# Crossed gram blocks by DMA, and a new order for masks, exponentials and w_low in a gated delta-rule kernel

**Profile.** One profiled execution on the slowest core, in us unless ns is written; L12 is line 12 of the kernel. 1 busy time (PEld: TensorE's weight loads), 2 busy tenths in 40 slices (PEclk: granted clock), 3 DMA queues, 4 the chain that ended last, 5 costly groups with the idle time before them and its releaser, 6 DMA issues.

```text
span 652.4 us, 15567 instructions
## 1 busy us (share of the span) xinstructions
PE 595.6 (91%) x5073; PEld 490.3 (75%) x5073; DVE 551.9 (85%) x2056; ACT 442.6 (68%) x1510; POOL 322.7 (49%) x408
## 2 busy tenths in 40 slices
PE   6667899999989999999899999998999886999996
PEld 6555768776968787769687868696878663999995
DVE  2988989999999999999999999999999975555554
ACT  3434759796867697868676978686779695462331
POOL 2536282846472728374727293737272822143332
PEclk9668999999999999999999999999999997999999
DMA  7250100030111010201110101010000220000000
GB/s 241 101 98 5 62 1 34 2 82 1 35 34 35 32 33 3 80 4 33 34 47 20 34 3 34 1 34 9 26 8 29 92 103 0 2 1 2 17 18 33
DMA packets 11951, 23.85 MB, mean 37 GB/s; under 512 B 2144, under 2 KB 5600, under 8 KB 11488
## 3 DMA queue, kind: packets, MB, share of 16 engines
q1 hardware_dynamic: 11872, 22.87, 12.1%
HBM read 21.75 MB, written 1.11 MB: 35 GB/s over the span
## 4 chain that ended last, share of the span: by engine, by line
PE 67%; DVE 14%; issue 7%; ACT 7%; POOL 3%; DMA 0%; SPq 0%; POOLq 0%; DVEq 0%; ACTq 0%
PE bank L491 8%; PE bank L726 6%; PE bank L510 6%; PE bank L808 6%; PE bank L712 5%; PE bank L740 4%; DVE conv L1239 3%; PE bank L824 3%; PE bank L733 3%; ACT bank L997 2%; PE bank L621 2%; PE bank L689 2%; PE bank L702 2%; PE bank L592 2%; PE bank L612 2%
## 5 line engine op out<-in xcount | busy, mean ns | idle before, releaser
L1239 DVE SCALAR_TENSOR_TENSOR conv<-bank,w_conv,conv 128x256 f32<-128x256 f32 x288 | 128.7, 478 | 10.6 <-ACT conv L868 5.3
L1656 POOL TENSOR_TENSOR HF<-zsub,cst 128x256 f32<-128x256 f32 x32 | 22.5, 723 | 142.2 <-DVE zsub L1281 142.2
L1277 DVE TENSOR_TENSOR zprod<-sub,zsub 128x20 f32<-128x20 f32 (+15 forms) x512 | 81.2, 199 | 0.0
L1281 DVE TENSOR_REDUCE zsub<-zprod 128x4 f32<-128x20 f32 (+15 forms) x512 | 75.3, 188 | 0.0
L491 PE MATMUL bank<-xb_hi,w_hi 128*128 128x262 f32 x192 | 64.4, 336 | 6.2 <-ACT bank L997 4.6
L868 ACT ACTIVATE conv<-bank,w_conv 128x256 f32<-128x256 f32 x96 | 43.7, 469 | 29.0 <-PE bank L491 21.5
L510 PE MATMUL bank<-wo,OT 128*128 128x256 f32 x256 | 61.6, 385 | 0.0
L1552 POOL TENSOR_TENSOR rms<-ssum,pw 128x8 f32<-128x8 f32 x16 | 26.2, 1636 | 69.8 <-DVE ssum L1215 69.8
L491 PE MATMUL bank<-xb_lo,w_hi 128*128 128x262 f32 x192 | 56.4, 294 | 0.0
L491 PE MATMUL bank<-xb_hi,w_lo 128*128 128x262 f32 x192 | 56.0, 292 | 0.0
L1590 POOL TENSOR_TENSOR sub<-coef 128x256 f32<-128x256 f32 (+1 forms) x64 | 55.6, 888 | 0.0
(11 more groups left out here) (178 smaller groups left out, 1893.3 us busy)
## 6 DMA issues: line engine op xcount, KB each, us to landing
DT<-cum_rows SPq DMA_DIRECT2D x16, 512.0 KB, 4.9
w_raw<-wqkvT SPq DMA_DIRECT2D x3, 768.0 KB, 7.4
wg_raw<-wgT SPq DMA_DIRECT2D x4, 512.0 KB, 5.6
wo<-owT SPq DMA_DIRECT2D x4, 512.0 KB, 5.0
x_res<-xtok SPq DMA_DIRECT2D x2, 512.0 KB, 6.1
ff_all<-wgateT SPq DMA_DIRECT2D x1, 1024.0 KB, 4.7
ff_all<-wupT SPq DMA_DIRECT2D x1, 1024.0 KB, 8.3
ff_all<-wdownT SPq DMA_DIRECT2D x1, 1024.0 KB, 10.2
```

The source lines that it names most:

```text
L1239: stt(out=conv[:, m], in0=view[:, :, HALO - i:XW - i], scalar=w_conv[:, bj * TILES + m, TAPS - 1 - i:TAPS - i], in1=conv[:, m], op0=ALU.mu ...
L1277: tt(out=zprod[:, b, :, 0:t + 1], in0=sub[:, b, :, t, 0:t + 1], in1=zsub[:, b, :, 0:t + 1], op=ALU.mult).then_inc(z_prod.sem, 1)
L1281: nc.vector.tensor_reduce(zsub[:, b, :, t + 1], zprod[:, b, :, 0:t + 1], AX.X, ALU.add)\
```

**Old kernel.**

| | before |
|---|---|
| median of 3 runs | 653.35 us (652.45 to 654.99) |
| profiled execution | 654.17 us, span 652.4 us |
| PE busy | 595.6 us, 91% |
| VectorE (DVE) busy | 551.9 us, 85% |
| ScalarE (ACT) busy | 442.6 us, 68% |
| GpSimd (POOL) busy | 322.7 us, 49% |
| chain that ended last | PE 67%, DVE 14%, issue 7%, ACT 7%, POOL 3% |

**Task.**

```python
qkv = silu(causal_dwconv(x @ qkv_w.T, taps=4))
q, k = l2norm(q) * DK ** -0.5, l2norm(k)            # 16 heads of q, 4 of k and v
alpha = exp(log_sigmoid(x @ gk_w.T) / 16); beta = sigmoid(x @ b_w.T)
for t in range(S):                                   # per batch and head
    state = state * alpha[t]
    delta = (v[t] - k[t] @ state) * beta[t]
    state = state + outer(k[t], delta)
    o[t]  = q[t] @ state
y = (rmsnorm(o) * out_norm_w * silu(x @ g_w.T)) @ o_w.T
x = layernorm(x + y)
x = layernorm(x + (silu(x @ w_gate.T) * (x @ w_up.T)) @ w_down.T)
```

**Modification.** The two copies of crossed gram blocks leave GpSimd and become two DMA transfers from SBUF to SBUF, issued by SyncE. GpSimd masks the rows of DT at the start of the step instead of after the sub tiles. ScalarE takes the exponentials of the first batch ahead of keep_ot and those of the second at the end of the step. The w_hi copy goes ahead of the second tanh of q, and w_low goes between the first and the second halves of sub.

```diff
+            def cross_gram(step):
+                g = gram[step % 2]
+                gram_kept.wait(sp, step, 1)
+                gh_ready.wait(sp, step - 2, 6)
+                sp.dma_start(gx[step % 2][sides[0]], g[sides[1], :, sides[1]]).then_inc(ld_gx, 16)
+                sp.dma_start(gx[step % 2][sides[1]], g[sides[0], :, sides[0]]).then_inc(ld_gx, 16)
...
@@ TensorE, join_y
-                        gx_done.wait(pe, chain, 2)
+                        pe.wait_ge(ld_gx, 32 * (chain + 1))
@@ ScalarE, keep_gram
+                if step > 1:
+                    act.wait_ge(ld_gx, 32 * (step - 1))
@@ ScalarE, emit
                 if run:
                     copy_hn(2)
+                if build is not None and build < LAST and group_start(build + 1):
+                    w_high(build + 1)
                 if build is not None:
                     tanh(qT[bp_][:, 2:4], 4, 2, build)
...
-                if build is not None and build < LAST and group_start(build + 1):
-                    w_high(build + 1)
                 if finish:
                     for b in range(B):
                         scale_o(last_step, b)
+                if build is not None:
+                    exp_rows(build, 0)
                 if finish:
                     keep_ot(last_step, 0, fill[FILL.index("O0") % 3])
...
                 if build is not None:
-                    exp_rows(build)
+                    exp_rows(build, 1)
@@ GpSimd, emit
+                if run and build is not None:
+                    mask_rows()
                 if finish:
                     inverse_rms(last_step)
...
                 if build is not None:
-                    cross_gram()
...
                         form_sub(b, 0)
+                    if build < LAST and group_start(build + 1):
+                        w_low(build + 1)
                     form_sub(0, 1)
                     form_sub(1, 1)
...
-                if build is not None and build < LAST and group_start(build + 1):
-                    w_low(build + 1)
-                if run and build is not None:
-                    mask_rows()
```

More of the change, by code:

```diff
@@ L295, in build_program @@
         tap_sum, taps_done, silu_done = sig("tap_sum", 12), sig("taps_done", 6), sig("silu_done", 3)
-        gram_kept, gx_done = sig("gram_kept", 1), sig("gx_done", 2)
+        gram_kept, ld_gx = sig("gram_kept", 1), sem("ld_gx")
         gm_done, gc_done, kk_chain, bp_done, v_done = (
@@ L407, in emit @@
                     load_rows(build)
+                if build is not None:
+                    cross_gram(build)
                 if build is not None and group_start(build) and group(build) < HKV - 1:
@@ L893, in high_wg, with exp_rows @@
                 fn(wg_hi[:], wg_raw[:], ACT.Copy).then_inc(wg_hi_done.sem, 1)
-            def exp_rows(step):
-                for b in range(B):
+            def exp_rows(step, *batches):
+                for b in batches:
                     dmask_done.wait(act, step, b + 1)
@@ L1042, in emit @@
                 if chain == 0:
-                    exp_rows(0)
+                    exp_rows(0, 0, 1)
                 if build is not None:
@@ L1562, in emit @@
                     bp_ = build % 2
[L1564 to L1582, removed]
                 def form_sub(b, half):
```

**After the run.** New time over old: 1.0285, so slower.

The changed kernel took 671.65 us, median of 6 runs (669.46 to 673.61), against 653.32 us for the kernel before, timed beside it (649.44 to 655.59). The ratio is 1.0285, 95% interval 1.0247 to 1.0323: slower by 2.85%, 18.3 us. The profiled execution took 669.46 us with a span of 667.7 us, 15.3 us more than the span of before.

What follows compares the result with a forecast made beforehand. TensorE and VectorE were taken to alternate at the limit, TensorE's first delta product waiting for VectorE's masked tile HT. 653.35 - 3.0 - 1.8 - 0.8 = 647.8; with a little lost at the seams 648.5 us, range 645.0 to 652.3.

Steps and rivals of the forecast that it cites:

- Splitting steps: Three steps where w_low held eps (L1370) 2.79 us: w_low between sub's halves gives back 0.6 us each, 1.8 in all.
- The strongest way to slower: Silu stopped by w_low until 389.2: three steps lose about 2.6 us each, total 658 us; chance of slower 0.09.
- Ordinary steps with state: Mask moved from beside eps (L1370), ahead of TensorE's delta product: eight steps give back 0.37 us each, 3.0 us.
- Steps without state: First zprod pair, 1.14 us beside the mask against about 0.29 later: four steps gain 0.2 us each, 0.8 in all.
- Transfers and exponentials: Gx copies and exponentials move into or out of idle time, transfers have most of a step to land: nothing.

**Why the prediction was wrong.**

**The main cause.** In the three splitting steps (those that split the next group's weights) the earlier w_hi copy (1.47 us) put VectorE's silu right behind the start of the moved w_low, and GpSimd's one long operation held it: 3.86 us instead of 0.98. TensorE waited 3.61 us for PT, the tile that VectorE forms behind silu, and its clock fell to half in the wait. The three steps grew from 34.4 to about 40.2 us, 17.5 us together; with gains and losses elsewhere the profiled span grew by 15.3 us. With w_hi put back behind the tanh and nothing else, the kernel took 647.22 us instead of 671.65 and was faster than before by 1.2%; with w_low alone put back, 651.30 us.

**Splitting steps, forecast to gain 0.6 us each: the step that failed.** They lost 5.7 to 6.0 us each. The prediction saw that silu would come 1.35 us later and that w_low would run then, but let silu pass at its usual time. The trace of the kernel before warned: an eight-column operation had been held 2.79 us there by the same w_low. What the traces show is that beside w_low, sub and the mask, VectorE operations whose inputs are all in SBUF (silu, eps, zprod) are held until the GpSimd operation under way ends, while those that read PSUM (PT, W, R, the taps) are not. Cut into six, w_low held silu to 1.18 us. The Trainium skill, "SBUF — State Buffer", section "SBUF: two separate sides", calls the port pair that VectorE and GpSimd share an exclusive lock for the whole instruction, taken by VectorE operations in a two-port mode, or with two SBUF inputs against a GpSimd operation that reads SBUF. Silu has two SBUF inputs and this trace agrees, 3.86 us beside one operation and 1.18 us beside six. But not every GpSimd operation holds: beside its rms operation, on eight columns, VectorE's gsel, with both inputs in SBUF too, took 0.19 us and was done before rms ended, which does not fit that rule. Timeline of the changed kernel:

```profile
319.87 1.64 POOL L1566 TENSOR_TENSOR rms<-ssum,pw 128x8 f32<-128x8 f32 x1 [1.10 <-DVE ssum L1229]
...
320.79 0.19 DVE L1327 TENSOR_TENSOR gsel<-gc,cst 128x32 f32<-128x32 f32 x1
```

**The strongest way to slower: right in kind, wrong in size.** The prediction named this very stop, at 2.6 us a step and 658 us in all, and gave it too small a chance. Missing was TensorE's clock. The longer wait itself is 3.61 us against 1.25 us for the wait in the same steps before, 2.4 us more. Behind it the second half of a state product took 2.07 us against about 1.0, the products of the last join (HF, W) 1.97 against 1.14, the transposes 1.97 against 1.10, the state-query products 3.10 against 1.95: 3.9 us more. The two parts account for the 6.2 us by which the delta product starts later in its step (22.67 us from its start against 16.46). With three idle-filling products in the wait, the clock stayed at 1.00 and the kernel took 660.88 us, 10.8 us less; in the profiles the three steps gave back 11.6 us. So about 11 of the 18.3 us were the clock. The Trainium skill, "TensorE: Matmul & The Clock Gate", Part 1, has TensorE at 1.2 GHz once it has been idle and at 2.4 GHz when busy; the granted clock here shows those two levels, 0.50 and 1.00.

**Ordinary steps with state, forecast to gain 0.37 us each: failed.** (Of the four chunks of a group, chunk 0 is the step without state and chunk 2 splits weights; the ordinary ones are chunks 1 and 3.) The eps operation shrank as said, from 0.57 to 0.16 us, but the masked tile it stands before was not what TensorE waited for. In the kernel before, in a step of chunk 1, the tile was done at 357.81, and the delta product started at 358.35 straight behind TensorE's own previous product. From there to the next step's rms it took 17.50 us before and 17.50 us after. The wait for that tile stood in the list of waits three times in twelve steps, all of them splitting steps; the prediction carried it over to the others. Chunk 3 gained 0.1 us a step. The steps of chunk 1 grew by about 0.3 us, with both weight moves undone as well; where that comes from was not found.

**Steps without state, forecast to gain 0.2 us each: wrong in sign.** The zprod pair fell from 1.14 to 0.22 us. But TensorE waits about 1.5 us for W in these steps, before and after, and in the profiled execution of the changed kernel its clock fell behind that wait in all three of them in the middle of the kernel, in that of the kernel before in none. With the clock down such a step took 31.9 us against 30.84 before; in kernels where it stayed up, 30.3. Of that gain, 0.3 us a step is lost again in chunk 1 behind it: with both weight moves undone, chunks 0 and 1 together took 63.03 us where the clock stayed up, against 63.29 before. What decides whether the clock falls was not found.

**Transfers and exponentials, forecast to give nothing: no loss shown.** The transfers of the crossed gram blocks landed 1.9 us after issue (median), and no wait for them shows. With both weight moves undone, the rest took 649.97 us, 0.6% less than before; what transfers, masks and exponentials each give was not measured. The start, 5.65 us shorter in the profile, was not forecast; in the five later kernels, which share its code, the same point lay between 112.7 and 115.9 us against 110.85 in the changed kernel and 116.50 before, so only part of it can be the change's.

**What to carry to other kernels.**

Before a long GpSimd operation is moved, list the VectorE operations with all inputs in SBUF that can start beside it: each may be held to its end, as silu was here for 3.86 us, and work that reads PSUM is the company it should have. Price a new wait of TensorE not only by its length but by the slower clock behind it, which here cost 3.9 us a step against 2.4 us of longer wait. And read in the list of waits how often a wait occurs before multiplying what one step shows by all steps.

**What the runs showed of the hardware that was not expected.**

Added work made the kernel faster: three products of no use in each of three waits took 10.8 us off the median.

The same short wait of TensorE can cost the clock or not. In the kernel with w_hi put back behind the tanh, two steps without state have the same wait. Timeline of TensorE there, first the one, then the other:

```profile
188.22 1.14 PE L602 MATMUL bank<-HF,W 64*64 64x64 f32 x16 [1.48 <-DVE W L1276]
189.29 1.23 PE L508 MATMUL bank<-cst,gated 128*128 128x128 f32 x8
...
317.22 1.14 PE L602 MATMUL bank<-HF,W 64*64 64x64 f32 x16 [1.48 <-DVE W L1276]
318.29 1.09 PE L508 MATMUL bank<-cst,gated 128*128 128x128 f32 x8
```

Windows of the same kernel right behind, columns as above:

```profile
189.30:191.30 2.00, 2.00 (x15) 2.00 (x14) 1.97 (x16) 1.27 (x2) 0.66 (x2) 0.70 0.08 11
191.30:194.00 2.70, 2.70 (x15) 2.66 (x14) 2.70 (x25) 1.73 (x6) 0.00 (x0) 0.59 0.93 146
...
318.30:320.30 2.00, 2.00 (x20) 2.00 (x19) 1.97 (x16) 1.27 (x2) 0.67 (x2) 1.00 0.03 11
```

After 1.48 us of waiting in each, the granted clock fell in the first and stayed at 1.00 in the second; the steps took 31.94 and 30.30 us. So a step has two lengths, 1.6 us apart, and a gain of half a microsecond in it can be hidden by which of them a run shows.
